# Layer norm and its turned tiles ahead of context scaling in the set-up of an attention-LSTM and mixture kernel

## The chip, the cores and the metric

One core of a Trainium2 chip runs the kernel. The metric is the device time of one execution in microseconds (us), as the median of the runs shown. In the text an engine is called by its job: TensorE (PE in the rows, with PEld for its weight loads), VectorE (DVE), ScalarE (ACT), GpSimd (POOL), SyncE (SP), which issues most transfers.

## The reference, cut to what matters

Sixteen sequences of 64 tokens with 512 features pass through two gated layers. The first layer has an attention-LSTM that runs over the 64 tokens one after the other, and a mixture of 16 experts; the second has grouped attention over the context and another mixture.

```python
h = layernorm(x)                                  # (16, 64, 512)
enc_proj = einsum('btd,ad->bta', ctx, Wa_h)       # context, once
for each token:                                   # 64 steps, state s, c, alpha
    f = conv(alpha, conv_w)
    e = va . tanh(enc_proj + s @ Wa_s.T + f @ Wa_f.T + ba), masked by length
    alpha = softmax(e);  g = alpha @ ctx
    y = tanh(g @ L_gy_w.T + L_gy_b + s @ L_sy.T) @ L_yy_w.T + L_yy_b
    gates = h_token @ L_ys.T + s @ L_ss.T + g @ L_gs_w.T + L_gs_b
    c = sig(f_) * c + sig(i_) * tanh(c_);  s = sig(o_) * tanh(c)
x = x + tanh(g_xattn[0]) * y
x = x + tanh(g_ffn[0]) * mixture_0(layernorm(x))  # top 4 of 16 and a shared expert
x = x + tanh(g_xattn[1]) * attention(layernorm(x), ctx)
x = x + tanh(g_ffn[1]) * mixture_1(layernorm(x))  # top 2 of 16 and a shared expert
```

## The kernel before, in words

Each engine runs its own program, written out by hand; they meet at semaphores. All loads of the set-up are issued by SP on one queue. The set-up ahead of the loop over the 64 tokens has these pieces:

- *Comb and toep.* The convolution and Wa_f are multiplied into one matrix (L1093). VectorE takes its largest value (L442 to L447, with TensorE turning a column into a row at L1105 and spreading a number over the partitions at L1107), scales it (L452, comb), and SP stores comb to DRAM (L332) and reads it back as two overlapping windows of 1 MB (L339). ScalarE casts them to 16 bits (toep, L968) and VectorE puts the rest that the cast lost into the upper half (L495).
- *enc.* TensorE multiplies the context in two halves (L1095), VectorE adds the bias (L455).
- *Context scaling.* TensorE multiplies the context by the gate weights in eight tiles (L1101), ScalarE copies them to ctxw (L962), VectorE takes the largest absolute value of each tile (cabs, L458, then cscale, L460). TensorE turns cscale (L1109), VectorE takes the largest (crow, L462 and L463), TensorE spreads it (L1111), and VectorE derives the scales and scales ctxw (L465 to L471). ScalarE casts that to 16 bits (cwh, L964); VectorE puts the rest into its second part (L493).
- *Layer norm.* Once all eight tiles of x have landed, VectorE takes their statistics (L416, L421, L423), POOL raises them to the power -0.5 (rstd, L858), and VectorE normalises tile by tile (L435). TensorE turns each tile with four transposes (L1089) into one of two banks, and ScalarE copies it to hidT (L957).
- *State weights.* When the whole list of small loads (WLOADS) has landed, VectorE scales and splits the recurrent weights into three 16-bit parts and builds the mask (L479 to L490); this ends in w_ready.
- *Gates ahead.* For all tokens at once TensorE multiplies hidT by lysT in four blocks of 8 matmuls (L1118; each of four products takes two passes), into banks 4 to 7. VectorE adds the bias, scales, and evicts each block (pre, L500).

Then the first location matmuls (L1135, L1137) start the loop, once pre_used, enc_used, comb_rdy, cw_rdy and toep_rest are all there.

Order within each engine ahead of the loop. SP: context loads, x, then waits for comb, stores it, issues gsb, lysT and ws, waits for the store, reads the windows, issues the other small loads (va last), then the loads for the later attention. VectorE: comb, enc, context scaling, layer norm, state weights, cwh's rest, toep's rest, four evictions. ScalarE: ctxw copies, cwh cast, eight hidT copies, toep cast. TensorE: L1093, L1095, L1101, the four small matmuls L1105 to L1111, eight turned tiles, a wait for w_ready, four gate blocks, then the loop.

## Time and profile before

| | us |
|---|---|
| median of 3 runs | 1385.16 (1384.78 to 1385.4) |
| profiled execution, whole | 1387.18 |
| its span, first to last instruction | 1385.4 |
| TensorE busy in the span | 1111.1 (80%) |
| VectorE busy | 641.8 (46%) |
| ScalarE busy | 374.5 (27%) |
| POOL busy | 203.8 (15%) |

The profile is of one execution. Busy shares are means over stages with different limits; what a change in one stage is worth is read in that stage. The set-up is the first 54 us of the span. A row of a time line has start, duration, engine, line, operation, output and input, the count of instructions merged into it, and in brackets the idle time of the engine ahead of it with what ended it. A piece of the chain of waits has start, duration and what it was. The granted clock (PEclk) is TensorE's, where 1.00 is 2.4 GHz and 0.50 is 1.2 GHz.

### The profile page before, as it was taken

The page shows a single profiled execution, that of the slowest core. Times are in us where ns is not written, and L with a number is a line of the kernel's source. Part 1 is how long each engine was busy: PE and PEld are TensorE (multiplying, and loading weights), DVE is VectorE, ACT ScalarE, POOL GpSimd, SP SyncE. Part 2 cuts the span into 40 slices and gives each one's busy share as a digit, 9 for nine tenths or more (in the row PEclk, how much of TensorE's full clock was granted, in tenths as well). Part 3 has the DMA queues.
Part 4 walks back from the last instruction along what each step waited for, and adds up shares of the span by engine and source line. Part 5 has one row for each costly group of instructions (what it writes and reads, how often), then busy time and mean ns, then how long its engine had stood idle before and what let it go on. Part 6 is the DMA issues. An engine that isn't in the chain of part 4 may idle for free.

```text
span 1385.4 us, 35675 instructions
## 1 busy us (share of the span) xinstructions
PE 1111.1 (80%) x14151; PEld 733.5 (53%) x14152; DVE 641.8 (46%) x2224; ACT 374.5 (27%) x1198; POOL 203.8 (15%) x375
## 2 busy tenths in 40 slices
PE   3887777778787777862999999998477767897897
PEld 2576777777677777631444444443233333465653
DVE  5655555555545555356222222226768866421235
ACT  2322222222222222110222222220077830133320
POOL 0000000000000000000111111106422200022222
PEclk7755555555555555565999999999789989999998
DMA  7000000000000000113444562725300040187543
GB/s 204 15 3 3 3 3 3 3 3 3 3 4 3 3 3 3 48 61 120 176 136 136 182 215 88 284 103 153 89 1 0 0 153 23 60 260 247 184 129 115
DMA packets 38811, 111.68 MB, mean 81 GB/s; under 512 B 6485, under 2 KB 6869, under 8 KB 35990
## 3 DMA queue, kind: packets, MB, share of 16 engines
q1 hardware_dynamic: 17366, 56.29, 12.0%
q0 software_dynamic: 10080, 33.04, 8.2%
q10 hardware_dynamic: 11232, 20.45, 4.0%
q8 instruction: 99, 1.62, 0.5%
q14 instruction: 34, 0.28, 0.1%
HBM read 82.99 MB, written 26.77 MB: 79 GB/s over the span
## 4 chain that ended last, share of the span: by engine, by line
PE 53%; DVE 20%; issue 13%; ACT 7%; DMA 4%; SPq 1%; POOL 1%; POOLq 0%; DVEq 0%; ACTq 0%; PEld 0%; PEldq 0%
PE bank L1295 15%; PE bank L1158 9%; PE bank L1310 7%; PE bank L1179 4%; DMA work<-hid_d,tli 3%; PE bank L1229 2%; PE bank L1246 2%; PE bank L1282 2%; PE bank L1169 2%; DVE xres L786 2%; DVE encloc L506 2%; PE bank L1135 2%; ACT prob L977 2%; ACT pact L1051 2%; ACT tg L980 2%
## 5 line engine op out<-in xcount | busy, mean ns | idle before, releaser
L1295 PE MATMUL bank<-region,work 128*128 x624 | 235.5, 522 | 4.0 <-POOLq L890 4.0
L1295 PEld LDWEIGHTS bank<-region,work 128*128 128x128 f32 x624 | 116.2, 196 | 81.3 <-issue 73.6
L1158 PE MATMUL bank<-va,th 128*16 128x2 f32 x4096 | 126.4, 167 | 21.0 <-ACT th L975 21.0
L1158 PEld LDWEIGHTS bank<-va,th 128*16 128x16 f32 x4096 | 119.3, 103 | 39.5 <-ACT th L975 38.0
L748 DVE SCALAR_TENSOR_TENSOR ga<-gth,bank 128x256 f32<-128x256 f32 (+1 forms) x78 | 28.7, 368 | 238.6 <-ACT gth L1018 238.6
L894 POOL DMA_INDIRECT work<-hid_d,tli x78 | 74.1, 950 | 419.3 <-PE bank L1282 226.7
L1135 PE MATMUL bank<-al,region 128*128 128x16 f16 x2080 | 115.8, 175 | 19.8 <-DVE al L553 18.9
L1310 PE MATMUL bank<-region,zT 128*128 x250 | 121.1, 597 | 1.2 <-DVE zT L755 1.2
L1135 PEld LDWEIGHTS bank<-al,region 128*128 128x128 f16 x2080 | 105.5, 104 | 29.1 <-DVE al L553 27.3
L1137 PE MATMUL bank<-al,region 128*128 128x16 f16 x2080 | 106.7, 174 | 0.0
L1137 PEld LDWEIGHTS bank<-al,region 128*128 128x128 f16 x2080 | 102.2, 104 | 0.0
L975 ACT ACTIVATE th<-pact 128x112 f32<-128x112 f32 (+1 forms) x320 | 73.3, 282 | 100.3 <-DVE pact L527 100.3
L1229 PE MATMUL bank<-region,hidT 128*128 128x512 f32 x192 | 87.3, 598 | 0.0
L506 DVE SCALAR_TENSOR_TENSOR encloc<-bank,wback,enc 128x128 f32<-128x128 f32 (+2 forms) x193 | 75.9, 393 | 3.1 <-PE bank L1137 1.1
L1282 PEld LDWEIGHTS bank<-const,work 128*128 128x128 f32 x312 | 38.4, 144 | 65.7 <-DMA work<-hid_d,tli 32.8
L1310 PEld LDWEIGHTS bank<-region,zT 128*128 128x128 f32 x250 | 47.6, 191 | 47.8 <-issue 46.1
L1014 ACT COPY work<-bank 128x512 f32<-128x512 f32 x78 | 45.7, 586 | 99.5 <-PE bank L1282 60.7
L1246 PE MATMUL bank<-region,zT 128*128 128x512 f32 x96 | 50.9, 656 | 24.7 <-DVE zT L598 24.7
L1023 ACT ACTIVATE work<-bank 128x512 f32<-128x512 f32 x78 | 46.6, 598 | 86.6 <-PE bank L1310 86.6
L980 ACT ACTIVATE tg<-gsum,tscale 128x32 f32<-128x32 f32 x64 | 20.6, 321 | 179.9 <-DVE gsum L557 179.9
L755 DVE COPY zT<-bank 128x256 f32<-128x256 f32 (+1 forms) x78 | 29.0, 372 | 82.0 <-PE bank L1302 82.0
L1282 PE MATMUL bank<-const,work 128*128 128x128 f32 x312 | 49.6, 283 | 20.3 <-DMA work<-hid_d,tli 19.0
(244 smaller groups left out, 1618.3 us busy)
## 6 DMA issues: line engine op xcount, KB each, us to landing
y_d<-work ACTq DMA_DIRECT2D x78, 256.0 KB, 2.1
region<-in_w SPq DMA_DIRECT2D x16, 1024.0 KB, 5.3
region<-in_w SPq DMA_DIRECT2D x32, 512.0 KB, 5.3
hid_d<-hid SPq DMA_DIRECT2D x16, 256.0 KB, 3.9
region<-in_w SPq DMA_DIRECT2D x16, 256.0 KB, 4.8
region<-in_s SPq DMA_DIRECT2D x3, 1024.0 KB, 4.8
xres<-in_x SPq DMA_DIRECT2D x8, 256.0 KB, 4.1
region<-comb_d SPq DMA_DIRECT2D x2, 1024.0 KB, 10.5
```

The costliest lines, as they stand in the source:

```text
L506: return v.scalar_tensor_tensor(encloc[:, u0 * B:u1 * B], loc(u0, u1), wback[:, 0:1], enc[:, u0 * B:u1 * B], ALU.mult, ALU.add)
L894: g.indirect_dma_start(out=xg[b % 2][:, :], out_offset=None, in_=hd[m], in_offset=bass.IndirectOffsetOnAxis(ap=tli[:, b:b + 1], axis=0)).t ...
L975: c.activation(th[:, u0 * B:u1 * B], pact[:, u0 * B:u1 * B], ACT.Tanh).then_inc(s["th_rdy"], 1)
L1135: ins = t.matmul(dst, toep[:, w], al2[:, 0, 0:B], start=(u in FIRST), stop=False)
L1137: ins = t.matmul(dst, toep[:, w], al2[:, 1, 0:B], start=False, stop=(u + 1 in FIRST or u == NU - 1))
L1158: ins = t.matmul(EB[0:B, 2 * u:2 * u + 2], th[:, u * B:(u + 1) * B], va2[:, :], start=False, stop=(u == NU - 1))
L1179: ins = t.matmul(GT[:, q, 0:2, 2 * j:2 * j + 2], cwh[:, k, j, q * P:(q + 1) * P], al2[:, :, B + 2 * j:B + 2 * j + 2], start=(k == 0), stop ...
L1229: ins = t.matmul(bank[p_][:, :], hidT[:, c, i * P:(i + 1) * P], wshr[m][0][:, h, c, :], start=(c == 0), stop=(c == HC - 1))
L1246: ins = t.matmul(bank[3 + n % 2][:, :], zT[n % 2][:, c, :], wshr[m][1][:, n // NT, c, :], start=(c == 0), stop=(c == 1))
L1282: ins = t.transpose(bank[b.par][:, c * P:(c + 1) * P], xg[b.par][:, c * P:(c + 1) * P], ident)
L1295: ins = t.matmul(bank[2 + b.par][x * TG:(x + 1) * TG, 0:2 * I], xgT[b.par][:, c, x * TG:(x + 1) * TG], up[:, bass.ds(at[x], 1), c, :].rear ...
L1310: ins = t.matmul(bank[5][x * TG:(x + 1) * TG, :], zT[b.par][:, c, x * TG:(x + 1) * TG], down[:, bass.ds(at[x], 1), c, :].rearrange("p x n ...
```

## The change

It reorders the set-up, and touches nothing from the loop on apart from one wait in the routing.

- SP: lysT is taken out of WLOADS, gets its own semaphore (lys_in), and is issued right behind x, followed by gsb, ws and lens; then comes the wait for comb and its store, then lsyT, gyb and yyT, then the wait for the store and the windows, then the rest.
- VectorE: the statistics of x come ahead of cabs; tiles 0 to 2 are normalised behind cabs, ahead of crow; tiles 3 to 7 behind crow, ahead of the scales.
- TensorE: the turn for comb (L1105 before) comes right behind L1093, its spreading matmul (L1107) between the two halves of enc. The turn of cscale, tiles 0 to 3, the spreading of crow, tiles 4 and 5, the first gate block, tiles 6 and 7, then the other three gate blocks follow. Each gate block waits for the tiles it reads and no longer for w_ready; that wait comes behind them. The four blocks go first half of the tokens first.
- ScalarE: the eight hidT copies come ahead of the cast of cwh.
- The routing's wait on place_rdy is replaced by the chained semaphore of VectorE.

```diff
@@ -294,14 +294,14 @@
         GT = bank[5][:, 0:2 * 3 * B].rearrange("p (q s b) -> p q s b", q=2, s=3)
         UP = slice(HS, P)
 
-        names = """x_in e_in scale_in scale_mm w_in l_in dchain  rstd_rdy hid_rdy tr_rdy tr_used pre_mm pre_used toep_mm comb_rdy comb_st toep_in toep_hi toep_rest
+        names = """x_in lys_in e_in scale_in scale_mm w_in l_in dchain  rstd_rdy hid_rdy tr_rdy tr_used pre_mm pre_used toep_mm comb_rdy comb_st toep_in toep_hi toep_rest
         cw_mm cw_used cw_rdy
         enc_mm enc_used w_ready init_rdy loc_a loc_b loc_c sw_rdy pact_rdy th_rdy al_rdy eb_rdy nmax_rdy p_rdy d_rdy at_rdy
         alT_rdy gt_rdy gs_rdy tg_rdy c2_rdy tc_rdy s_rdy prebuf_rdy ahist_rdy shist_rdy pb_free
         yg_mm yg_rdy y_mm x1_rdy out_done st_rdy stat_rdy 
         qk_rdy v_rdy as_mm  smx_rdy am_rdy aexp_rdy at_mm aT_rdy ao_mm ao_used attb_mm att_x exp_in""".split()
         for mo in MOES:
-            names += [f"{mo.tag}_{n}" for n in """hid_st logit_mm  act_done route_oh pos_mm  place_rdy low_rdy hot_mm w_ok w_use
+            names += [f"{mo.tag}_{n}" for n in """hid_st logit_mm  act_done route_oh pos_mm  low_rdy hot_mm w_ok w_use
             list_rdy eb_rdy w_in0 w_in1 w_in2 w_in3 xg_in0 xg_in1 xt_mm xt_rdy h_mm th_rdy  z_rdy zt_mm zt_rdy o_mm ob_rdy ob_st0 ob_st1
             sw_in sh_mm sh_th sh_z sh_zt sh_ztr sh_o sh_x yg_in0 yg_in1 yg_in2 yg_in3 yg_in4 yg_in5 yg_used""".split() if n != f"w_in{mo.R}"]
         s = {n: sem(n) for n in names}
@@ -311,7 +311,8 @@
 
         ELOADS = [(const[:, :], a["const"]), (ctxT[:, :, :], a["ctxT"]), (lgsy[:, :], a["lgsyT"]), (wahT[:, :], a["wahT"]),
                   (bacol[0:A, :], a["ba"]), (bacol[A:P, :], a["ba"]), (wafT[:, :], a["wafT"]), (convp[:, PAD:PAD + KW], a["convw"])]
-        WLOADS = [(gsb[:, :], a["gsb"]), (lys[:, :, :], a["lysT"]), (ws[:, :], a["ws"]),
+        PRE = [(0, 0), (1, 0), (0, 1), (1, 1)]
+        WLOADS = [(gsb[:, :], a["gsb"]), (ws[:, :], a["ws"]),
                   (lens_i[:, :], a["lens"]), (lsyT[UP, :], a["lsyT"]), (gyb[:, :], a["gyb"]), (yyT[:, :], a["yyT"]),
                   (gates_g[:, :], a["gg"]), (gw[:, :, :, :], a["gw"]), (bias0[:, :], a["bias0"]),
                   (va2[0:A, 1:2], a["va"]), (va2[A:P, 0:1], a["va"])]
@@ -328,16 +329,19 @@
             sp.dma_start(dst, src).then_inc(s["e_in"], 16)
             for i in range(NT):
                 sp.dma_start(xres[:, i, :], a["x"][i * P:(i + 1) * P, :]).then_inc(s["x_in"], 16)
+            sp.dma_start(lys[:, :, :], a["lysT"]).then_inc(s["lys_in"], 16)
+            for dst, src in WLOADS[:3]:
+                sp.dma_start(dst, src).then_inc(s["w_in"], 16)
             sp.wait_ge(s["comb_rdy"], 1)
             sp.dma_start(comb_d[0:KWP, :], comb[0:KWP, :]).then_inc(s["comb_st"], 16)
-            for dst, src in WLOADS[:3]:
+            for dst, src in WLOADS[3:6]:
                 sp.dma_start(dst, src).then_inc(s["w_in"], 16)
             sp.wait_ge(s["comb_st"], 16)
 
             windows = bass.AP(comb_d.tensor, 0, [[A, T], [1, T * A]])
             for half in range(2):
                 sp.dma_start(tr_f[half * T:(half + 1) * T, :], windows).then_inc(s["toep_in"], 16)
-            for dst, src in WLOADS[3:]:
+            for dst, src in WLOADS[6:]:
                 sp.dma_start(dst, src).then_inc(s["w_in"], 16)
             for dst, src in LLOADS:
                 sp.dma_start(dst, src).then_inc(s["l_in"], 16)
@@ -422,12 +426,12 @@
                 link(ins)
                 v.tensor_scalar(vareps[:, :], mv[:, :, 1], EPS, None, ALU.add).then_inc(s["stat_rdy"], 1)
 
-            def layernorm_apply(n):
+            def layernorm_apply(n, tiles=range(NT)):
 
                 v.wait_ge(s["rstd_rdy"], n)
                 if n >= 3:
                     v.wait_ge(s["f0_hid_st"], 16 * NT)
-                for i in range(NT):
+                for i in tiles:
                     src, dst = xres[:, i, :], hid[:, i, :]
                     if n == 3:
                         src = src.rearrange("p (g r d) -> p g r d", g=G, r=R)
@@ -453,27 +457,28 @@
                             ALU.mult).then_inc(s["comb_rdy"], 1)
             v.wait_ge(s["enc_mm"], 1)
             v.tensor_scalar(enc[:, :], bank[2][:, :], bacol[:, 0:1], None, ALU.add).then_inc(s["enc_used"], 1)
+            v.wait_ge(s["x_in"], 16 * NT)
+            for i in range(NT):
+                tile_stats(i)
+            layernorm_stats(1)
             for j in range(8):
                 v.wait_ge(s["cw_used"], j + 1)
                 ins = v.tensor_reduce(cabs[:, j:j + 1], ctxw[:, j, :], AX.X, ALU.max, apply_absolute_value=True)
             link(ins)
             v.tensor_reduce(cscale[:, :], cabs[:, :], AX.X, ALU.max).then_inc(s["scale_in"], 1)
+            layernorm_apply(1, range(0, 3))
             v.wait_ge(s["scale_mm"], 3)
-            link(v.tensor_reduce(crow[:, :], bank[1][0:1, 0:P], AX.X, ALU.max))
+            link(v.tensor_reduce(crow[:, :], bank[3][0:1, 0:P], AX.X, ALU.max))
             v.tensor_scalar(crow[:, :], crow[:, :], 1e-3, None, ALU.max).then_inc(s["scale_in"], 1)
+            layernorm_apply(1, range(3, NT))
             v.wait_ge(s["scale_mm"], 4)
-            link(v.tensor_copy(cmax[:, :], bank[1][:, 0:1]))
+            link(v.tensor_copy(cmax[:, :], bank[3][:, P:P + 1]))
             link(v.reciprocal(cscale[:, :], cmax[:, :]))
             v.tensor_scalar(tscale[:, :], cmax[:, :], 0.5 / (WTOP * PSCALE), None, ALU.mult)
             v.tensor_scalar(yscale[:, :], cmax[:, :], 1.0 / (WTOP * PSCALE), None, ALU.mult)
             v.tensor_scalar(gscale[:, :], cscale[:, :].broadcast_to([P, 2]), WTOP * PSCALE, None, ALU.mult)
             link(v.tensor_scalar(ctxw[:, :, :], ctxw[:, :, :], cscale[:, 0:1], WTOP, ALU.mult, ALU.mult))
             v.tensor_scalar(gscale[0:HS, 1:2], gscale[0:HS, 1:2], 2.0, None, ALU.mult).then_inc(s["cw_rdy"], 1)
-            v.wait_ge(s["x_in"], 16 * NT)
-            for i in range(NT):
-                tile_stats(i)
-            layernorm_stats(1)
-            layernorm_apply(1)
 
             v.wait_ge(s["w_in"], 16 * NW)
             v.tensor_copy(lens_f[:, :], lens_i[:, :])
@@ -494,8 +499,7 @@
             v.wait_ge(s["toep_hi"], 1)
             v.tensor_tensor(toep[T:P, :], tr_f[T:P, :], toep[T:P, :], ALU.subtract).then_inc(s["toep_rest"], 1)
 
-            for n in range(4):
-                gp, hf = n // 2, n % 2
+            for n, (gp, hf) in enumerate(PRE):
                 v.wait_ge(s["pre_mm"], n + 1)
                 v.tensor_scalar(pre[:, hf * 32:(hf + 1) * 32, gp, :], bank[4 + n][:, :].rearrange("p (l b) -> p l b", b=B),
                                 gsb[:, gp:gp + 1], gscale[:, gp:gp + 1], ALU.add, ALU.mult).then_inc(s["pre_used"], 1)
@@ -714,8 +718,7 @@
                 v.tensor_scalar(slow_i[:, 0:NK], sloti[:, 0:NK], P - 1, None, ALU.bitwise_and)
                 link(v.tensor_scalar(shigh_i[:, 0:NK], sloti[:, 0:NK], 7, None, ALU.arith_shift_right))
                 v.tensor_copy(slow[:, 0:NK], slow_i[:, 0:NK])
-                v.tensor_copy(shigh[:, 0:NK], shigh_i[:, 0:NK]).then_inc(q("place_rdy"), 1)
-                v.wait_ge(q("place_rdy"), 1)
+                link(v.tensor_copy(shigh[:, 0:NK], shigh_i[:, 0:NK]))
                 shared_step(m, 3)
 
                 for part in range(4):
@@ -960,9 +963,9 @@
             for j in range(8):
                 c.wait_ge(s["cw_mm"], j + 1)
                 c.copy(ctxw[:, j, :], bank[4 + j % 4][:, 0:NG]).then_inc(s["cw_used"], 1)
+            transposed(1)
             c.wait_ge(s["cw_rdy"], 2)
             c.copy(cwh[:, 0, :, :], ctxw[:, :, :]).then_inc(s["cw_used"], 1)
-            transposed(1)
 
             c.wait_ge(s["toep_in"], 32)
             c.copy(toep[:, :], tr_f[:, :]).then_inc(s["toep_hi"], 1)
@@ -1080,8 +1083,8 @@
 
         @block.tensor
         def _(t):
-            def turn_hidden(n):
-                for i in range(NT):
+            def turn_hidden(n, tiles=range(NT)):
+                for i in tiles:
                     t.wait_ge(s["hid_rdy"], (n - 1) * NT + i + 1)
                     if i >= 2:
                         t.wait_ge(s["tr_used"], (n - 1) * NT + i - 1)
@@ -1091,8 +1094,13 @@
 
             t.wait_ge(s["e_in"], 16 * NE)
             t.matmul(bank[3][0:KWP, 0:A], convp[:, :], wafT[:, :], start=True, stop=True).then_inc(s["toep_mm"], 1)
+            t.wait_ge(s["scale_in"], 1)
+            t.transpose(bank[0][0:1, 0:P], wabs[:, :], ident).then_inc(s["scale_mm"], 1)
             for t2 in range(2):
                 ins = t.matmul(bank[2][t2 * A:(t2 + 1) * A, :], wahT[:, :], ctxT[:, :, 1 - t2:T:2].rearrange("d b u -> d u b"), start=True, stop=True)
+                if t2 == 0:
+                    t.wait_ge(s["scale_in"], 2)
+                    t.matmul(bank[0][:, 0:1], cn("ones", 1), wrow[:, :], start=True, stop=True).then_inc(s["scale_mm"], 1)
             ins.then_inc(s["enc_mm"], 1)
             t.wait_ge(s["cw_rdy"], 1)
             for j in range(8):
@@ -1101,24 +1109,27 @@
                 t.matmul(bank[4 + j % 4][:, 0:NG], ctxT[:, 2 * j:2 * j + 2, :].rearrange("d h t -> d (h t)"), lgsy[:, :], start=True,
                          stop=True).then_inc(s["cw_mm"], 1)
 
-            t.wait_ge(s["scale_in"], 1)
-            t.transpose(bank[0][0:1, 0:P], wabs[:, :], ident).then_inc(s["scale_mm"], 1)
-            t.wait_ge(s["scale_in"], 2)
-            t.matmul(bank[0][:, 0:1], cn("ones", 1), wrow[:, :], start=True, stop=True).then_inc(s["scale_mm"], 1)
-            t.wait_ge(s["scale_in"], 3)
-            t.transpose(bank[1][0:1, 0:P], cscale[:, :], ident).then_inc(s["scale_mm"], 1)
-            t.wait_ge(s["scale_in"], 4)
-            t.matmul(bank[1][:, 0:1], cn("ones", 1), crow[:, :], start=True, stop=True).then_inc(s["scale_mm"], 1)
-            turn_hidden(1)
-            t.wait_ge(s["w_ready"], 1)
-            t.wait_ge(s["tr_used"], NT)
-            for n in range(4):
-                gp, hf = n // 2, n % 2
+            def gates_ahead(n):
+                gp, hf = PRE[n]
+                t.wait_ge(s["tr_used"], 4 * (hf + 1))
                 for c in range(HC):
                     ins = t.matmul(bank[4 + n][:, :], lys[:, c, gp * 2 * HS:(gp + 1) * 2 * HS],
                                    hidT[:, c, hf * 512:(hf + 1) * 512], start=(c == 0), stop=(c == HC - 1))
                 ins.then_inc(s["pre_mm"], 1)
 
+            t.wait_ge(s["scale_in"], 3)
+            t.transpose(bank[3][0:1, 0:P], cscale[:, :], ident).then_inc(s["scale_mm"], 1)
+            turn_hidden(1, range(0, 4))
+            t.wait_ge(s["scale_in"], 4)
+            t.matmul(bank[3][:, P:P + 1], cn("ones", 1), crow[:, :], start=True, stop=True).then_inc(s["scale_mm"], 1)
+            turn_hidden(1, range(4, 6))
+            t.wait_ge(s["lys_in"], 16)
+            gates_ahead(0)
+            turn_hidden(1, range(6, NT))
+            for n in range(1, 4):
+                gates_ahead(n)
+
+            t.wait_ge(s["w_ready"], 1)
             t.wait_ge(s["pre_used"], 4)
             t.wait_ge(s["enc_used"], 1)
             t.wait_ge(s["comb_rdy"], 1)
```

## Rows read from the trace of the kernel before

**Rows 1.** Chain of waits, 0 to 80 us: start us, us, what.

```profile
16.07 2.97 DMA comb_d<-comb
...
24.82 11.19 DMA va<-in_va
...
39.49 14.01 PE bank L1118 x32
...
54.40 0.18 PE bank L1135
...
56.15 0.09 PE bank L1152 x3
...
61.07 0.87 PE bank L1179 x32
```

**Rows 2.** Time line of ScalarE ahead of the loop.

```profile
23.98 2.33 ACT L964 CAST cwh<-work 128x2560 f16<-128x2560 f32 x1 [9.29 <-DVE gscale L471]
...
38.27 1.08 ACT L957 COPY hidT<-bank 128x512 f32<-128x512 f32 x2 [0.32 <-PE bank L1089]
39.24 3.61 ACT L968 CAST region<-region 128x4096 f16<-128x4096 f32 x1
```

**Rows 3.** Time line of VectorE ahead of the loop.

```profile
16.62 3.23 DVE L458 TENSOR_REDUCE cabs<-work 128x1 f32<-128x320 f32 x8
19.88 0.16 DVE L460 TENSOR_REDUCE cscale<-cabs 128x1 f32<-128x8 f32 x1
...
23.88 4.83 DVE L416 BATCH_NORM_STATS2 stats<-xres 128x6 f32<-128x512 f32 x8
...
29.41 0.17 DVE L423 TENSOR_SCALAR vareps<-mv 128x8 f32<-128x8 f32 x1
31.45 3.74 DVE L435 TENSOR_SCALAR hid<-xres,mv,rstd 128x512 f32<-128x512 f32 x8 [1.87 <-POOL rstd L858]
...
39.36 2.81 DVE L493 TENSOR_TENSOR cwh<-work,cwh 128x2560 f16<-128x2560 f32 x1
42.88 4.42 DVE L495 TENSOR_TENSOR region<-region 64x4096 f16<-64x4096 f32 x1 [0.72 <-ACT region L968]
47.34 1.53 DVE L500 TENSOR_SCALAR region<-bank,gsb,gscale 128x512 f32<-128x512 f32 x2
```

**Rows 4.** Tile xres: duration ns min/median/max, first and last start; time to landing.

```profile
L330 SPq DMA_DIRECT2D xres<-in_x x8: 356/432/432, 4.8 to 8.0; - x8
...
DMA to landing us min/median/max: 2.6/4.1/5.8
```

**Rows 5.** Time line of TensorE ahead of the loop.

```profile
7.34 2.39 PE L1095 MATMUL bank<-ctxT,wahT 128*64 128x512 f32 x4
...
9.66 4.58 PE L1101 MATMUL bank<-lgsy,ctxT 128*128 128x320 f32 x16
...
21.01 0.58 PE L1111 MATMUL bank<-crow,const 1*128 1x1 f32 x2 [0.55 <-DVE crow L463]
...
32.05 5.23 PE L1089 MATMUL bank<-const,hid 128*128 128x128 f32 x24 [10.46 <-DVE hid L435]
...
35.75 1.29 PEld L1089 LDWEIGHTS bank<-const,hid 128*128 128x128 f32 x8 [0.28 <-issue]
...
37.61 1.12 PE L1089 MATMUL bank<-const,hid 128*128 128x128 f32 x8 [0.33 <-ACT hidT L957]
```

**Rows 6.** Stretches: length, busy time (count) of five engines, PEclk, DMA share, GB/s.

```profile
32.00:36.60 4.60, 4.55 (x20) 3.71 (x20) 3.74 (x11) 2.35 (x4) 0.00 (x0) 0.50 0.98 200
36.80:39.40 2.60, 1.60 (x13) 1.08 (x11) 2.42 (x10) 2.20 (x5) 0.00 (x0) 1.00 0.07 16
39.40:53.50 14.10, 14.00 (x32) 6.00 (x32) 9.53 (x6) 3.56 (x2) 0.00 (x0) 1.00 0.00 1
...
57.30:64.00 6.70, 5.38 (x161) 5.01 (x158) 2.80 (x17) 1.43 (x7) 0.42 (x2) 0.50 0.01 2
```

**Rows 7.** Stretch with L1202 alone, 65x512 matmuls: PE, PEld, PEclk, DMA.

```profile
581.80:595.80 14.00, 13.98 (x16) 4.87 (x16) 0.50 0.11 44
```

## Prediction, before the change was run

> **What bounds the kernel now.** I read the chain of waits first, over the start of the span. It shows which event ends last at each step ahead of the loop. comb is stored to DRAM and read back as windows; the last small load (va) lands 11.19 us after its issue, at 36.01; VectorE then prepares the state weights; 32 matmuls of L1118 take 14.01 us from 39.49 to 53.50; VectorE evicts the last of them, and the first location matmul, the loop's entry, starts at 54.40 [rows 1]. Everything behind 54.40 (64 rounds of the loop, whose steps wait for one another, then the two mixtures and the attention) is left as it is, so a shift of 54.40 is a shift of the end.
>
> Next the time lines of ScalarE and VectorE [rows 2, 3]: they give a price for every piece that is moved, and show that VectorE did context scaling (L458 to L471) before the statistics (L416) although x had landed at about 13.9: the last x load is issued at 8.0 and the longest landing is 5.8 [rows 4]. Last, TensorE's pieces and its granted clock in stretches [rows 5, 6].
>
> **What L1118 waits for.** Its true inputs are hidT and lysT. In the code it also waits for w_ready, which is the end of VectorE's preparation, which waits for the whole list of small loads, va last. The change takes that wait out. It is this wait that ended last [rows 1].
>
> **The change part by part**, as a new time line in us from the start.
>
> *Layer norm ahead of the scaling.* L416 starts when x has landed, 13.9, if enc is added by then. From L416's start to the end of L423 took 29.58 - 23.88 = 5.70 [rows 3], so statistics end at 19.6. The eight cabs reductions and cscale, 3.42 from 16.62 to 20.04 [rows 3], stand between them and the first normalised tile: 23.0. POOL's power for rstd took until 31.45, 1.87 after L423, so it is ready at 21.5, hidden beside cabs. If cabs were not there, the 1.87 would be bare.
>
> *Turned tiles.* From the first L435 to the first transpose 0.60 [rows 3, 5]: TensorE begins at 23.6. Tiles 0 to 3 took 35.75 - 32.05 = 3.70 [rows 5], so 27.3. Then TensorE waits for crow (scale_in 4); VectorE has normalised three tiles by 24.4 (3.74 / 8 each [rows 3]) and needs two instructions on one row for crow, so it is there well before 27.3, and the wait costs nothing. Its one-column matmul costs 0.58 as L1111 did [rows 5]: 27.9. Behind it are queued tiles 4 and 5, whose price was 37.61 - 35.75 = 1.86: 29.8. The first gate block, 8 of the 32 matmuls at 14.01 / 32 = 0.438, is 3.50: 33.3. Its new wait for lysT holds up tiles 6, 7 and the other gate blocks, but lysT stands right behind x in SP's queue, and x is there at 13.9. Tiles 6 and 7 with both copies took from 37.61 to 39.35, so 1.74: ScalarE is free at 35.0.
>
> *ScalarE.* It now turns all eight tiles before cwh, so cwh and the cast of toep stand behind the first gate block, too. They cost 2.33 and 3.61 [rows 2]: 37.4 and 41.0. Before, cwh was done far ahead.
>
> *VectorE's end.* Its subtraction for toep follows the cast: 4.42, with 0.03 ahead of it, to 45.4. The other three gate blocks run beside that: 24 x 0.438 = 10.5 from 34.4 (33.3 plus L1089's 1.12 for two tiles), to 44.9. So all four evictions follow back to back: two took 1.53 [rows 3], four 3.06, and with 0.06 to TensorE the loop is entered at **48.55**. Against 54.40 that is 5.85 us.
>
> *The loads.* lysT, gsb and ws go ahead of the comb store, so they stand in front of the store and its windows in the queue, where before they stood behind the store; lens, lsyT, gyb and yyT come out from behind the windows. The comb itself is ready earlier: the turn of wabs (before, behind L1101) now stands behind L1093 alone, and comb's last matmul behind one half of L1095. So the store is issued earlier than 16.07 but queues behind more. For the landing of the last small load the bounds are 36.01 (nothing gained) and anything before 34.85, from where it costs nothing: preparation takes 39.36 - 36.01 = 3.35, cwh's subtraction 2.81 [rows 3], and both must end by 41.0. I take before 34.85, because fewer transfers are left behind the windows. At 36.01 the old row of VectorE stands: L493 ends at 42.17, then 0.03, 4.42, 3.06 and 0.06 give 49.74, a gain of 4.66. Nothing goes ahead of x in the queue, so I take its landing as it is.
>
> *enc.* Its two halves ran in 2.39 [rows 5], the second right behind the first; now the wait for wrow and a one-column matmul part them. Bounds: 2.39, and twice that if parted halves lose whatever they shared. From 7.34, with two small matmuls at L1111's 0.58, the worse end is 13.3, and VectorE's addition (as long as an eviction, 0.77) ends at 14.1: 0 to 0.2 behind x. I take 0. L1101's 4.58 [rows 5] then ends by 17.9, before cabs at 19.6.
>
> *Clock at the loop's entry.* TensorE now idles from 44.9 to 48.55 and may enter the loop at 1.2 GHz. The 64 location matmuls ahead of L1152 took 56.15 - 54.40, 0.027 each, right behind a stretch at 1.00; 32 of L1179 took 0.87 in the loop, also 0.027, where the clock was 0.50 [rows 1, 6]. So nothing. The wait on place_rdy, replaced by the chained semaphore, is the same wait in the same place: nothing.
>
> **Sum.** The profiled span is 1385.4, the profiled execution 1387.18 with what lies around it; the median of the runs is 1385.16, and the gain is taken off that: 1385.16 - 5.85 = **1379.3**. If the clock rises already among tiles 0 to 3, the tiles and the one-column matmul are up to 1 us shorter: 1378.3.
>
> **Rivals.**
>
> *Loads late.* The store queues behind lysT and ws, and the windows land no earlier. Price above: 4.66, so 1380.5. For it: the store itself took 2.97 with a free queue. Against: four loads less behind the windows.
>
> *First gate block at half clock.* In the old order L1118 found the clock at 1.00. TensorE will idle until 23, as it had idled for 10 us ahead of 32 [rows 5], and wakes with transposes alone. A matmul of 512 columns at 0.50 costs 13.98 / 16 = 0.874 [rows 7], so eight cost 3.49 more: entry at 52.0, 1382.8, or in between. Against it: the transposes of L1089 were TensorE's only work from 32.0 to 36.6 at 0.50, and from 36.8 the clock was 1.00, 2.7 us before the first L1118 [rows 6]. The Trainium skill, "TensorE: Matmul & The Clock Gate", section "Part 4: PE-mode transpose", says that transposes do not count as activity in the way matmuls do and the full clock does not engage for them. By that rule the first block begins cold here, and this trace disagrees with it.
>
> *Slower: all four gate blocks at half clock.* They are now cut by two tiles and preceded by waits. First block to 36.8, two tiles at 0.93 to 38.6, 24 x 0.874 to 59.6, an eviction with the steps around it 0.90 (from 53.50 to 54.40): 60.5, so 6.1 later than now, 1391.3. It is slower once a matmul of the last three blocks costs over about 0.76 on average. Against it: 14 us of the same matmuls held 1.00 [rows 6].
>
> *No change.* Something not seen, x landing late or an engine's queue out of order, takes the place of va's landing: 1385.2. Against it: each of the pieces above has a row and only the path through the tiles is long.
>
> **How the numbers follow.** Forecast 0.65, loads late 0.16, first block cold 0.10, all cold 0.04, no change 0.05. About what a measurement can tell here is 0.2%, 2.77 us: faster below 1382.39, slower above 1387.93. The forecast, the late loads and 0.04 of the cold block (a part of it cold) are faster: 0.85; the rest of that and no change 0.11; slower 0.04. The range goes from 1377.0, the fast end 1378.3 with some 1.3 for tiles and evictions closer than counted, to 1382.6, nearly the whole cold block; left out are all cold and no change.
>
> **What would show it.** Right: L416 starts near 13.9, the first transpose near 23.6, L1118 in blocks of 8 and 24 at 0.44 each, the cast of toep near 37.4, four evictions back to back, first location matmul near 48.5, and the loop's rounds as long as before. Wrong: x landing well after 14; VectorE waiting for a DMA at L479 beyond 34.85; 0.87 per gate matmul; evictions that wait for TensorE; or a gain at the loop's entry that is gone by the end.

## The result, and the profile after

The changed kernel took 1377.6 us as a median of 7 runs (1375.82 to 1381.8), the kernel before, timed beside it, 1385.4 (7 runs, 1383.77 to 1389.74): ratio 0.9939, 95% interval 0.9924 to 0.9954. On another chip the ratio was 0.9953 (0.9940 to 0.9966). Both intervals lie under 1, so the changed kernel is faster, by some 6.5 to 8.5 us or about 0.5%. The profiled execution has a span of 1380.0 us.

The chain of waits of the changed kernel ahead of the loop (start us, us, what) answers to [rows 1]:

```profile
8.04 5.67 DMA xres<-in_x
13.74 4.86 DVE stats L420 x8
...
19.47 3.15 DVE cabs L466 x8
...
23.31 3.53 PE bank L1092 x16
26.84 0.44 PE bank L1124 x2
27.28 1.03 PE bank L1092 x8
28.31 3.44 PE bank L1116 x8
31.75 0.45 PE bank L1092 x4
32.22 1.07 ACT hidT L960 x2
33.29 2.22 ACT cwh L968
35.52 3.52 ACT region L971
39.06 4.42 DVE region L500
43.51 2.98 DVE region L504 x4
...
46.58 0.17 PE bank L1146
```

It runs where the prediction put it: x, statistics, cabs, tiles, the first gate block (L1116), tiles 6 and 7, the two casts of ScalarE, VectorE's subtraction, four evictions (L504). The first location matmul is at 46.58 in place of 54.40: 7.82 us earlier. The load of va and the store of comb have left the chain, and of the 14.01 us of gate blocks 3.44 are left in it.

VectorE's time line of the same profile shows what was near the chain, beside [rows 3]:

```profile
13.74 4.85 DVE L420 BATCH_NORM_STATS2 stats<-xres 128x6 f32<-128x512 f32 x8 [0.24 <-DMA xres<-in_x]
...
31.52 0.14 DVE L484 CAST lens_f<-lens_i 16x1 f32<-16x1 int32 x1 [1.89 <-DMA va<-in_va]
...
34.69 0.23 DVE L495 TENSOR_SCALAR maskb<-const,lens_f 16x64 f32<-16x64 f32 x1
35.55 2.82 DVE L498 TENSOR_TENSOR cwh<-work,cwh 128x2560 f16<-128x2560 f32 x1 [0.63 <-ACT cwh L968]
```

x landed 0.24 us after VectorE was free for it, so comb and enc did not delay the statistics in this profile. The last small load came at 31.52, and the state weights ended at 34.69 + 0.23 = 34.92, ahead of the 35.52 at which ScalarE handed over cwh.

The granted clock among the tiles (stretch, busy time of five engines, PEclk, DMA share, GB/s), beside [rows 6]:

```profile
25.00:26.50 1.50, 1.50 (x8) 1.30 (x8) 1.50 (x4) 1.06 (x2) 0.00 (x0) 0.50 1.10 224
26.50:28.10 1.60, 1.60 (x12) 1.31 (x11) 1.02 (x7) 0.89 (x3) 0.00 (x0) 0.82 0.76 111
28.10:31.60 3.50, 3.50 (x11) 1.54 (x10) 1.58 (x4) 0.89 (x2) 0.00 (x0) 1.00 1.07 215
```

TensorE ran only transposes and the one-column matmul from 22.86 up to 28.1. The clock was 0.50 in tiles 2 and 3, and rose behind 26.5, so that tiles 4 and 5 took 1.03 us in the chain, where [rows 5] had 1.86 for a pair.

### The profile page after: what moved, and what is told of

Read it like the earlier page. It is cut to its first block, busy times and chain, and to the rows that moved or that the text cites. A ratio compares the mean times of both kernels' runs of the same rounds, so it can differ in the third digit from the quotient of the medians.

```text
span 1380.0 us, 35675 instructions
## 1 busy us (share of the span) xinstructions
PE 1114.7 (81%) x14151; PEld 735.1 (53%) x14152; DVE 640.7 (46%) x2224; ACT 374.4 (27%) x1198; POOL 203.8 (15%) x375
## 4 chain that ended last, share of the span: by engine, by line
PE 51%; DVE 21%; issue 13%; ACT 8%; DMA 4%; SPq 1%; POOL 1%; POOLq 0%; DVEq 0%; ACTq 0%
PE bank L1306 15%; PE bank L1169 9%; PE bank L1321 7%; PE bank L1190 4%; DMA work<-hid_d,tli 3%; PE bank L1240 2%; PE bank L1257 2%; PE bank L1293 2%; PE bank L1180 2%; DVE xres L789 2%; DVE encloc L510 2%; PE bank L1146 2%; ACT prob L980 2%; ACT tg L983 2%; ACT pact L1054 1%
```

## The experiments

The yardstick is the loop's entry, the start of the first location matmul in each profile, since it is sharper than the total: in fourteen profiles of all these kernels, span less entry, the time behind the entry, lay between 1327.0 and 1334.0 us (mean 1330.3) with no tie to what was changed ahead of it; before it was 1331.0, and three profiles of the changed kernel gave 1333.4, 1328.5 and 1328.3. The loop has no part in this: from the entry to the first matmul behind the loop it took 574.13 - 54.40 = 519.73 us before, 566.24 - 46.58 = 519.66 in the changed kernel, and 519.5 to 519.8 in every one of the fourteen. So the rounds are as long as before, and the 7 us arise in the mixtures and the attention behind the loop; what makes them differ there stays open. Most of the kernels below were run once, with the profile; a total and an interval are given for those that were timed.

**The wait alone** (wait_only, on the kernel before; the work is the same):

```diff
             turn_hidden(1)
-            t.wait_ge(s["w_ready"], 1)
+            t.wait_ge(s["w_in"], 16 * NW)
             t.wait_ge(s["tr_used"], NT)
...
+            t.wait_ge(s["w_ready"], 1)
             t.wait_ge(s["pre_used"], 4)
```

> The kernel before with one edit: the gate blocks wait for the loads of WLOADS (lysT among them) and for all turned tiles, and w_ready is waited for behind them. Theory (the tiles set the pace): in the kernel before the last copy to hidT ended at 39.35 us and the gate blocks began at 39.49, so the loop's entry moves by 0.1 to 0.2 only, from 54.40 to some 54.2. Rival (the wait for w_ready held the gate blocks up, as the prediction put it): entry 2 us or more earlier, under 52.5.

Entry 56.04, span 1386.0: no gain at all. From the time line of the three engines:

```profile
39.77 1.20 ACT L957 COPY hidT<-bank 128x512 f32<-128x512 f32 x2 [0.19 <-PE bank L1089]
...
40.66 0.24 DVE L490 TENSOR_SCALAR maskb<-const,lens_f 16x64 f32<-16x64 f32 x1
...
41.12 13.97 PE L1118 MATMUL bank<-hidT,lys 128*128 128x512 f32 x32 [0.77 <-ACT hidT L957]
```

The gate blocks now start behind the last hidT copy (39.77 + 1.20 = 40.97), and the state weights end at 40.90: the two limits lie 0.1 apart here, as in the kernel before. Taking away the wait for w_ready buys nothing. That the entry is 1.64 later than 54.40 comes from ahead of the gate blocks: L1101 took 5.69 us in this execution in place of 4.58 [rows 5], and the eight tiles 0.4 more than before. The rival (2 us or more) falls.

**The wait put back** (wait_back, on the changed kernel):

```diff
             t.wait_ge(s["lys_in"], 16)
+            t.wait_ge(s["w_ready"], 1)
             gates_ahead(0)
...
-            t.wait_ge(s["w_ready"], 1)
             t.wait_ge(s["pre_used"], 4)
```

> The changed kernel with one part undone: the wait for w_ready stands ahead of the first gate block again. There w_ready came at 34.92 us and the first gate block began at 28.15. Theory (one path through first gate block, tiles 6 and 7, two casts, subtraction, evictions): first block 34.95 to 38.4, copies done at 40.1, and 13.3 us from there, so entry near 53.4 in place of 46.58. Rival (the casts and VectorE have slack): entry under 50.

Entry 55.76, later than the kernel before. Its chain:

```profile
27.02 1.09 PE bank L1092 x8
...
34.63 6.35 PE bank L1116 x8
...
41.45 1.07 ACT hidT L960 x2
...
55.76 0.18 PE bank L1146
```

The block starts near the expected 34.95, at 34.63, but takes 6.35 us in place of 3.44: TensorE had idled since 28.1, and the granted clock was 0.50 from 34.63 to 38.0 and 0.66 from there to 41.0. So the expected 53.4 is missed by 2.4 us on the side of the theory, which holds: what delays the first block delays the entry, and here by more than the wait (9.2 us for a block that starts 6.3 later). It is also the price of a first block that begins at half clock, which the prediction's second rival had put at 3.49 more and which here was 2.91, as the clock rose within the block.

**VectorE's order undone** (stats_late, on the changed kernel):

```diff
-            v.wait_ge(s["x_in"], 16 * NT)
-            for i in range(NT):
-                tile_stats(i)
-            layernorm_stats(1)
             for j in range(8):
...
+            v.wait_ge(s["x_in"], 16 * NT)
+            for i in range(NT):
+                tile_stats(i)
+            layernorm_stats(1)
+            layernorm_apply(1)
             v.wait_ge(s["w_in"], 16 * NW)
```

The two partial calls of layernorm_apply go, and TensorE's one-column matmul for crow moves ahead of tile 0.

> The changed kernel with VectorE's order undone: context scaling first, then statistics and all tiles; TensorE's small matmuls stand ahead of the tiles, tiles 0 to 5 ahead of the first gate block. Theory (the order on VectorE carries the gain): cabs cannot start before the last ctxw copy near 19.7 us, scaling ends at 24, statistics at 30, rstd bare to 32, first tile near 32.4 in place of 23.31, so 9 us later, and entry near 55.5, or some 53.5 if L1109 runs earlier. Rival (the removed wait carries it): entry under 50.

Entry 54.62, between the two values expected. Its chain:

```profile
23.04 4.76 DVE stats L420 x8
...
28.82 1.68 POOL rstd L860
...
31.13 4.58 PE bank L1091 x20
...
54.62 0.17 PE bank L1144
```

Statistics start at 23.04, POOL's power is bare on the chain (28.82, 1.68 us), and the first tile comes at 31.13, 7.8 us after 23.31; the entry is 8.0 later. With the wait gone but the old order on VectorE all of the gain is lost, as it is with the new order and the old wait. In this arrangement the two parts are worth nothing apart and 7.8 us together. Both runs keep the first gate block ahead of tiles 6 and 7, though, so a late block also holds up the last hidT copies and ScalarE's two casts. With all eight tiles ahead of the four blocks, which was not run for either, an estimate from these rows puts the entry near 52: for stats_late 36.35 + 1.1 for the two tiles + 13.74 + 0.95 = 52.1, and for wait_back 34.63 + 13.74 + 2.91 + 0.95 = 52.2. So that either part is worth nothing in every order is not shown.

**The loads' order undone** (old_loads, on the changed kernel):

```diff
-            sp.dma_start(lys[:, :, :], a["lysT"]).then_inc(s["lys_in"], 16)
-            for dst, src in WLOADS[:3]:
-                sp.dma_start(dst, src).then_inc(s["w_in"], 16)
             sp.wait_ge(s["comb_rdy"], 1)
             sp.dma_start(comb_d[0:KWP, :], comb[0:KWP, :]).then_inc(s["comb_st"], 16)
-            for dst, src in WLOADS[3:6]:
+            sp.dma_start(lys[:, :, :], a["lysT"]).then_inc(s["lys_in"], 16)
+            for dst, src in WLOADS[:2]:
                 sp.dma_start(dst, src).then_inc(s["w_in"], 16)
...
-            for dst, src in WLOADS[6:]:
+            for dst, src in WLOADS[2:]:
```

> The changed kernel with the order of the loads undone: the store of comb stands right behind x, then lysT, gsb and ws, and lens, lsyT, gyb and yyT behind the windows. lysT keeps its own semaphore. Theory (VectorE's preparation had 0.6 us to spare, 34.92 against 35.55): the last small load lands between 31 and 33 in place of 31.52, and entry stays within 0.5 of 46.58. Rival (loads late, as the prediction had it): the last small load at 36, entry near 49.7.

Entry 47.28. VectorE's time line:

```profile
31.79 0.14 DVE L482 CAST lens_f<-lens_i 16x1 f32<-16x1 int32 x1 [2.09 <-DMA va<-in_va]
...
36.26 2.83 DVE L496 TENSOR_TENSOR cwh<-work,cwh 128x2560 f16<-128x2560 f32 x1 [1.06 <-ACT cwh L966]
```

The last small load came at 31.79 in place of 31.52, and VectorE still waited for ScalarE's cwh (1.06 us), so the loads were not on the chain; the 0.7 us lie among the tiles, where tiles 0 to 5 with the one-column matmul took 6.01 us in place of 5.00, tiles 4 and 5 alone 1.67 in place of 1.03. With comb early, the new order of the loads gives nothing measurable: comb is done at 11.6 in place of 16.0, and its store and the windows go out that much sooner.

**comb late** (comb_late, on the changed kernel):

```diff
-            t.wait_ge(s["scale_in"], 1)
-            t.transpose(bank[0][0:1, 0:P], wabs[:, :], ident).then_inc(s["scale_mm"], 1)
             for t2 in range(2):
...
-                if t2 == 0:
-                    t.wait_ge(s["scale_in"], 2)
-                    t.matmul(bank[0][:, 0:1], cn("ones", 1), wrow[:, :], start=True, stop=True).then_inc(s["scale_mm"], 1)
...
+            t.wait_ge(s["scale_in"], 1)
+            t.transpose(bank[0][0:1, 0:P], wabs[:, :], ident).then_inc(s["scale_mm"], 1)
+            t.wait_ge(s["scale_in"], 2)
+            t.matmul(bank[0][:, 0:1], cn("ones", 1), wrow[:, :], start=True, stop=True).then_inc(s["scale_mm"], 1)
             def gates_ahead(n):
```

> The changed kernel with the two small matmuls for comb put back behind L1109. comb is then ready near 16 to 18 us in place of 11.6, and VectorE, which runs in order, starts the statistics behind it and enc, near 17 to 19 in place of 13.74. Theory (VectorE's order from x on sets the entry): entry 3 to 5 us later, 49.6 to 51.6, with the windows landing later but still ahead of their cast. Rival (comb only feeds the windows, which have room): entry within 0.5 of 46.6.

Entry 49.66, 3.1 later. The chain's pieces on VectorE:

```profile
16.05 0.66 DVE enc L459
16.71 4.76 DVE stats L420 x8
...
49.66 0.17 PE bank L1146
```

Since VectorE runs in order, comb's place sets when the statistics of x may start: 16.71 in place of 13.74, 2.97 us. So a third part was needed: the two small matmuls ahead of L1109 are worth 3 us of the 7.8. The last small load came at 34.02 in this run, between the 31.52 of the changed kernel and the 36.01 of the kernel before.

**The clock among the tiles** (clock_kept, then clock_kept_to_tiles; both add matmuls whose results are not used):

```diff
+            t.wait_ge(s["stat_rdy"], 1)
+            for _ in range(6):
+                t.matmul(bank[1][:, 0:NG], ctxT[:, 14:16, :].rearrange("d h t -> d (h t)"), lgsy[:, :], start=True, stop=True)
             t.wait_ge(s["scale_in"], 3)
```

The first version has five and no wait.

> The changed kernel with five added matmuls of 320 columns (a repeat of L1109's, into a bank that a tile overwrites) behind the last of L1109, in the time in which TensorE idled from 19.3 to 22.86 us, so that the tiles meet the full clock; the added results are not used. Theory (the prediction's tile term was too long because the clock rose among the tiles; what is left of it at half clock costs the rest): tiles 0 to 3 with the one-column matmul take under 2.8 us in place of 3.9, entry near 45.4 in place of 46.58. Rival (ScalarE's copies or VectorE set the pace of the tiles): entry within 0.3 of 46.6.

Entry 46.27 in place of the expected 45.4. The granted clock had fallen to 0.50 again by 23.1, as TensorE turned the first tile, so this run tells nothing of the theory:

```profile
23.10:25.00 1.90, 1.90 (x9) 1.61 (x10) 1.87 (x6) 0.62 (x2) 0.00 (x0) 0.50 1.19 241
```

> As clock_kept, where the five added matmuls ended at 19.88 us and the clock was back at 0.50 when the first tile came; now six of them wait for the variance of x (19.1 us) and so last until about 22.4, right ahead of the turn of cscale. Their results are not used. Theory (the tiles run at half clock and that costs the tile stage): granted clock 1.00 from 23 to 27 us, tiles 0 to 3 with the one-column matmul in 2.8 us or less in place of 3.9, entry at 45.4 in place of 46.58 and 46.99. Rival (ScalarE's copies or the hand-over between the two banks set the pace of the tiles, the clock does not): clock at 1.00 and still 3.5 us or more.

Entry 45.22. The same stretch in its table of windows (columns as above):

```profile
23.10:25.00 1.90, 1.59 (x13) 1.27 (x14) 1.87 (x6) 1.07 (x2) 0.00 (x0) 1.00 1.31 267
```

The tiles in its chain of waits (start us, us, what):

```profile
23.02 0.67 PE bank L1092 x4
...
24.45 1.12 PE bank L1092 x8
25.56 0.31 PE bank L1127 x2
25.87 1.09 PE bank L1092 x8
26.96 3.44 PE bank L1116 x8
```

With the clock at 1.00 from the first tile on, tiles 0 to 3 with the one-column matmul take 25.87 - 23.02 = 2.85 us in place of 27.28 - 23.31 = 3.97. The theory's value was 2.8, the rival's 3.5 or more. So half clock among tiles 0 to 3 costs the changed kernel 1.1 us. At the full clock the chain goes through ScalarE's copy of tile 0, for which TensorE waits 0.31 us ahead of tile 2, so the rival's limit lies close behind.

**The changed kernel again** (changed_again):

> The changed kernel once more. If the set-up takes the same time in every execution, entry is at 46.6 us again. If the moment at which TensorE's clock rises among the tiles differs from execution to execution, tiles 4 and 5 take from 1.0 to 1.8 us and entry lies between 46.4 and 47.6; the end of the span may differ by 3 us or more either way from what happens behind 1100 us.

Entry 47.01; tiles 4 and 5 took 1.22 us in the chain. A third profile (changed_timed) has 46.09. The clock rises among the tiles at another point in each execution: from 26.50 to 28.10 the granted clock was 0.82 in the first profile, 0.56 in this one and 1.00 in the third. Tiles 0 to 5 with the one-column matmul took 5.00, 5.55 and 4.83 us, which is 0.7 of the 0.9 by which the entries lie apart. The span was 1375.5 us, 4.5 less than in the first profile although the entry was 0.4 later.

> The changed kernel, timed on the same chip as the one above. Theory (the entry's shift of 7.4 to 7.8 us is all there is to gain): 7 to 8.5 us under the kernel before, ratio 0.994 to 0.995, entry between 46.3 and 47.4. Rival (a part of the gain comes from behind the entry): 9 us or more.

Median 1379.49 of 5 runs against 1386.21 of 11, ratio 0.9953 (0.9940 to 0.9966), so 4.7 to 8.3 us, with 6.7 between the medians, a little under the expected 7 to 8.5. The rival (9 us or more) is outside this interval; the interval of the first timing, up to 10.5 us, does not exclude it. The time behind the entry (1333.4, 1328.5 and 1328.3 against 1331.0 before) shows no gain beyond its own spread.

**Tiles first** (tiles_first, tiles_first_timed; on the changed kernel):

```diff
+            turn_hidden(1, range(6, NT))
             t.wait_ge(s["lys_in"], 16)
-            gates_ahead(0)
-            turn_hidden(1, range(6, NT))
-            for n in range(1, 4):
+            for n in range(4):
                 gates_ahead(n)
```

> The changed kernel with tiles 6 and 7 turned ahead of the first gate block, nothing else. In the changed kernel ScalarE idled 3.23 us ahead of the copies of tiles 6 and 7. Theory (one path through the first gate block, until another limit shows): copies done near 29.9 us in place of 33.29, casts done near 35.8; then VectorE, which ends state weights at 34.9, does both subtractions and four evictions in 10.2, so entry at 45.2 to 45.5, 1.2 earlier than 46.58. Rival 1 (nothing but ScalarE's casts limits): 3.4 earlier, 43.2. Rival 2 (four gate blocks back to back limit): 29.2 + 14.0 + 0.9 = 44.1. Rival 3 (no limit there): 46.6.

Entry 44.52, 2.06 earlier. TensorE's pieces of its chain of waits:

```profile
27.14 0.60 PE bank L1092 x4
...
28.50 1.12 PE bank L1092 x8
29.61 13.74 PE bank L1116 x32
```

VectorE's time line of the same profile:

```profile
34.16 2.81 DVE L498 TENSOR_TENSOR cwh<-work,cwh 128x2560 f16<-128x2560 f32 x1
37.00 4.42 DVE L500 TENSOR_TENSOR region<-region 64x4096 f16<-64x4096 f32 x1
41.45 2.97 DVE L504 TENSOR_SCALAR region<-bank,gsb,gscale 128x512 f32<-128x512 f32 x4
```

The gate blocks end at 43.35, near what rival 2 counted, but the fourth eviction starts at 43.63 and ends at 44.42, since VectorE ran from the state weights on without a gap: two limits 0.3 us apart. The expected 45.2 was 0.7 too late, since the state weights ended at 34.2 in this execution and not at 34.9.

> The changed kernel with tiles 6 and 7 ahead of the first gate block, which entered the loop at 44.48 us, 2.1 to 2.5 earlier than the changed kernel's two profiles. Theory (everything behind the entry only moves with it): some 10 us under the kernel before, ratio near 0.993, and 2 us under the changed kernel. Rival (time behind the entry takes it back): no better than the changed kernel of the same call.

Median 1376.71 of 6 runs, ratio 0.9934 (0.9921 to 0.9948). It lies 2.8 us under the changed kernel timed beside it, but the two intervals overlap, so the totals alone do not show that it is faster. In its profile the entry was 45.86, and VectorE's time line shows why:

```profile
32.17 0.14 DVE L484 CAST lens_f<-lens_i 16x1 f32<-16x1 int32 x1 [2.60 <-DMA va<-in_va]
...
35.50 2.81 DVE L498 TENSOR_TENSOR cwh<-work,cwh 128x2560 f16<-128x2560 f32 x1
38.34 4.42 DVE L500 TENSOR_TENSOR region<-region 64x4096 f16<-64x4096 f32 x1
```

The last small load came at 32.17 here, and the subtraction for toep followed the one for cwh. With the tiles out of the way, the loads are the next limit: the last one landed 1.3 us later here than in tiles_first (32.17 against 30.83), and the entry followed by 1.3.

**All limits together** (three_together: tiles first, the six added matmuls, and all small loads ahead of the windows):

```diff
-            for dst, src in WLOADS[3:6]:
+            for dst, src in WLOADS[3:]:
                 sp.dma_start(dst, src).then_inc(s["w_in"], 16)
...
-            for dst, src in WLOADS[6:]:
-                sp.dma_start(dst, src).then_inc(s["w_in"], 16)
```

> The changed kernel with three edits: tiles 6 and 7 ahead of the first gate block, the six added matmuls that keep TensorE's clock up to the first tile (results not used), and all small loads ahead of the windows, since in the profile of tiles_first_timed the last small load (32.14 us) had become what the entry waited for. Theory (the limits now lie one behind the other: loads, tiles, gate blocks): small loads land by 22, windows 1 to 2 us later than 29.8, tiles done by 28.3, gate blocks end at 42.1, the last eviction follows: entry near 43.0, 3.6 under the changed kernel's 46.58, 11.4 under 54.40; ratio near 0.992. Rival (windows land too late now, beyond 33): entry 44.5 or more, as with tiles first alone.

Entry 43.08 against the expected 43.0. Its chain of waits, with the gate blocks and the entry:

```profile
28.39 13.74 PE bank L1114 x32
...
43.08 0.17 PE bank L1146
```

VectorE's evictions in its time line:

```profile
39.76 2.25 DVE L502 TENSOR_SCALAR region<-bank,gsb,gscale 128x512 f32<-128x512 f32 x3
42.17 0.81 DVE L502 TENSOR_SCALAR region<-bank,gsb,gscale 128x512 f32<-128x512 f32 x1 [0.16 <-PE bank L1114]
```

Only the last eviction waits for the gate blocks, which run without a gap. The windows came at 31.7, where ScalarE waited 0.43 us for them, so the rival (beyond 33) falls. Median 1375.92 of 4 runs against 1389.33 of 7, ratio 0.9903 (0.9882 to 0.9925). It is the lowest ratio of the kernels tried; of the changed kernel's two intervals the one around 0.9953 is clear of it, while the one around 0.9939 and that of tiles first overlap it by a hair.

## Why the prediction came out as it did

**The direction and the path** held: the chain runs through the pieces that the time line forecast, in their order. Off the chain two pieces were longer than the rows they were taken from: the two halves of enc took 1.97 us each, where 2.39 had held both, so that enc ended at 13.49, and L1109 took 6.64 in place of 4.58 and ended at 19.27 and not by 17.9. Neither delayed the path in this profile.

**The step that failed is the tile term, and with it the fast end of the range.** The forecast counted 23.6 to 29.8, 6.2 us, for tiles 0 to 5 and the one-column matmul, all at the pace of the old set-up [rows 5], and kept up to 1.0 for a clock that rises earlier. From the first tile to the first gate block it measured 28.31 - 23.31 = 5.00: tiles 4 and 5 took 1.03 in place of 1.86, as the clock rose about where they began, and tiles 0 to 3 with the one-column matmul 3.97 in place of 4.28. In six profiles with the same order of tiles and without added matmuls the term lay from 4.83 to 6.01, so that 6.2 was above all of them. The other 0.8 us are small pieces along the chain, each closer than counted: the first tile 0.3 earlier (half of it as VectorE started on x at 13.74 and not at 13.9), the tail of tiles 6 and 7 with the hidT copies 0.2 shorter, ScalarE's two casts 0.2, the rest under 0.1 each. So the entry was 46.58 and not 48.55, and in other executions 46.09 and 47.01. By the entry alone, 1385.16 - 7.82 = 1377.3, just inside the range. By the measured ratio 0.9939 the time is 1376.7 us, 0.3 below the range's 1377.0; the second timing's 0.9953 gives 1378.6, inside.

**The width.** The prediction took a shift of the entry for a shift of the end and built its fast end from the set-up alone. That left nothing for the time behind the entry, which varied by 7 us over the profiles, nearly all of it behind the loop. The three runs shown lay within 0.62 us, but the kernel before ran from 1383.77 to 1389.74 and the changed kernel from 1375.82 to 1381.8. With 5.00 in place of 6.2 the forecast would have been 1378.1, between the two measured values, and the fast end under both. On which side of 1377.0 the time fell, by 0.3 us, is chance within that spread.

**What L1118 waited for.** The prediction read the chain's last wait, w_ready, as the one that held the gate blocks. It was one of two: the last hidT copy ended 0.1 us earlier (38.27 + 1.08 [rows 2]), and wait_only showed that the wait alone is worth nothing. The sum was not hurt, since the forecast walked the whole path of the tiles.

**The loads** cost nothing, as forecast (31.52, bound 34.85), though not mainly for the reason given, that fewer transfers are left behind the windows: with the old order of the loads and the early comb the last one came at 31.79. The store of comb did take longer in the queue, as the rival said (the windows are issued at 16.4, 4.8 us after comb, where the store alone had taken 2.97), but comb was ready 4.5 earlier. The loads come back as a limit when the tiles are first, by 0.3 us in tiles_first and by more in tiles_first_timed.

**enc** cost nothing in the first profile, where x was waited for by 0.24 us. In changed_again the statistics follow enc without a wait, and start at 13.64, still ahead of the forecast 13.9.

**Clock at the entry.** From the first location matmul to L1163 it took 1.79 us in place of 1.75, so next to nothing, as forecast. The replaced wait in the routing shows nothing either: from the end of the loop it took 811.3 and 810.4 us in the two profiles with the old wait, and 807.2 to 814.2 in the twelve with the new.

**First block cold.** It did not happen: from 28.1 the clock was 1.00. The Trainium skill, "TensorE: Matmul & The Clock Gate", section "Part 4: PE-mode transpose", says that transposes do not engage the full clock. The measurement decides against it for this kernel: the granted clock rose while TensorE turned tiles, from 0.50 before 26.5 to 0.82 over the stretch from 26.5 to 28.1, as it had in the kernel before [rows 6]. wait_back shows what the rival would have cost had the block begun at half clock.

**Slower, no change.** The three later gate blocks were not at half clock: TensorE's time line of the changed kernel has their 24 matmuls in one row,

```profile
32.46 10.46 PE L1116 MATMUL bank<-hidT,lys 128*128 128x512 f32 x24
```

which is 0.436 each, as [rows 1] had them (14.01 / 32), and not the 0.76 from which that rival would have decided (by its own rows 0.74: the entry of 54.40 + 2.77 at which it starts, less 0.90 and 38.6, over 24). Nothing unseen took va's place.

## What to carry to other kernels

When the chain of waits names one wait as the last, look for the second that ends just under it: here two ended 0.1 us apart. Taking out the wait alone brought nothing, and in the changed kernel putting back either the wait or VectorE's old order lost all of the 7.8 us. Price a moved stage of transposes at both clocks, and let the range reach to the fast one in full. Measure a set-up by the position of the first instruction behind it, and the total only by many runs.

## What was not expected of the hardware

A wait put in front of the first gate block cost more than the wait: TensorE idled from 28.1 to 34.6 us, and the next eight matmuls ran at 0.79 us each in place of 0.43, at a granted clock of 0.50 up to 38.0. And the full clock came back at a different point among the tiles in each profile of the same kernel (granted clock 0.82, 0.56 and 1.00 from 26.50 to 28.10), so tiles 4 and 5 took 1.03 us in the chain in one and 1.22 in another.
